# A decay mask laid out by a skewed memory-to-memory transfer instead of an addition on GpSimd

### What is the reference?

```python
g = -exp(A_log) * softplus(a + dt_bias)          # log decay of each token and value head
def step(state, inp):
    q_t, k_t, v_t, g_t, b_t = inp
    state = state * exp(g_t)
    delta = (v_t - state^T k_t) * b_t
    state = state + k_t delta^T
    return state, state^T q_t
core = scan(step)                                 # 1024 steps, 2 sequences x 32 value heads
core_n = rms_norm(core) * norm_w * silu(z)
x = layernorm(x + core_n @ Wout.T)
x = layernorm(x + x @ (ffn_weight * scale).T + bias)
```

### What was edited?

The addition and `gm` go. `g_rows` becomes 256 numbers wide: 128 values of g_sum, then 128 times -1e30, which two new transfers at the start write. For each item, a transfer from DRAM to DRAM reads row j of the mask as 129 numbers (516 bytes) beginning j numbers further into the same row and packs the rows without a gap into `g_square`. Read again with rows of 128, row j then begins with the -1e30 that ended the rows before it, so that the triangle is in place. `gr` is loaded from there with a piece of 512 bytes for each partition and unit, and ScalarE reads `gr` itself. Both transfers stand at the end of SyncE's body, behind the zeroing, the square one item ahead of the load.

```diff
-        g_rows = nc.dram_tensor("g_rows", ((ITEMS + AHEAD + 1) * U, P), F32).ap()
+        g_rows = nc.dram_tensor("g_rows", ((ITEMS + AHEAD + 2) * U, 2 * P), F32).ap()
+        g_square = nc.dram_tensor("g_square", (2, U, P * (P + 1)), F32).ap()
...
+            sp.wait_ge(in_c, 16 * 5)
+            sp.dma_start(g_rows[0:ITEMS * U, P:].rearrange("(c p) i -> p c i", p=P),
+                         never.unsqueeze(1).broadcast_to([P, ITEMS * U // P, P])).then_inc(rows_via, 16)
+            sp.dma_start(g_rows[ITEMS * U:, P:], never[0:(AHEAD + 2) * U]).then_inc(rows_via, 16)
             sp.wait_ge(pre_d, 17)
...
-            def log_decays(m, ring):
-
-                sp.dma_start(gr[:, ring], g_rows[bass.ts(m, U)].rearrange("u i -> (u i)").unsqueeze(0).broadcast_to([P, U * P])).then_inc(rows_in, 16)
-
-            log_decays(0, 0)
+            def to_square(m, ring):
+
+                rows_m = g_rows[bass.ts(m, U)]
+                sp.dma_start(g_square[ring].rearrange("u (j d) -> u j d", j=P),
+                             bass.AP(rows_m.tensor, rows_m.offset, [[2 * P, U], [1, P], [1, P + 1]])).then_inc(squared, 16)
+
+            def log_decays(ring):
+
+                sp.dma_start(gr[:, ring], g_square[ring][:, 0:P * P].rearrange("u (j i) -> j u i", j=P)).then_inc(rows_in, 16)
+
+            to_square(0, 0)
+            to_square(1, 1)
+            sp.wait_ge(squared, 32)
+            log_decays(0)
...
-                wait(sp, g_gm, masked_m)
-                sp.wait_ge(rows_in, rows_m)
-                log_decays(t + AHEAD + 1, r % 2)
...
+                sp.wait_ge(rows_in, rows_m)
+                sp.wait_ge(squared, squared_m)
+                wait(sp, a_dec, decayed_m)
+                log_decays(r % 2)
+                to_square(t + AHEAD + 2, (r + 1) % 2)
...
-                act.wait_ge(g_gm, m1 + 1)
+                act.wait_ge(rows_in, 16 * (m1 + 1))
...
-                    nc.scalar.activation(dec[:, u], gm[:, u], ACT.Exp, bias=si[:, r1, 0, u:u + 1]).then_inc(a_dec, 1)
+                    nc.scalar.activation(dec[:, u], gr[:, (r + 1) % 2, P * u:P * (u + 1)], ACT.Exp, bias=si[:, r1, 0, u:u + 1]).then_inc(a_dec, 1)
...
-                pool.wait_ge(rows_in, 16 * (m1 + 1))
-                wait(pool, a_dec, 4 * m1)
-                wait(pool, a_on, m3 + 1)
-                nc.gpsimd.tensor_tensor(gm[:], gr[:, (r + 1) % 2].rearrange("p (u i) -> p u i", u=U), bc(never, 1, U),
-                                        ALU.add).then_inc(g_gm, 1)
```

More of the change, by code:

```diff
@@ L90, in build @@
         gr = sb("gr", [P, 2, U * P])
-        gm = sb("gm", [P, U, P])
         dec = sb("dec", [P, U, P])
@@ L134, in build @@
         in_x, in_w, in_c, in_wo = sem("in_x"), sem("in_w"), sem("in_c"), sem("in_wo")
-        in_acc, lanes_in, lanes_via, blocks_out, blocks_via, outs, rows_via, rows_in, zeroed = (
-            sem(n) for n in "in_acc lanes_in lanes_via blocks_out blocks_via outs rows_via rows_in zeroed".split())
+        in_acc, lanes_in, lanes_via, blocks_out, blocks_via, outs, rows_via, rows_in, squared, zeroed = (
+            sem(n) for n in "in_acc lanes_in lanes_via blocks_out blocks_via outs rows_via rows_in squared zeroed".split())
         (p_k, p_q, p_v0, p_v1, p_z, p_ks, p_qs, p_n, p_sq, p_x, p_w, p_xo, p_y, p_py,
@@ L148, in build @@
         d_tap = [sem(f"dve_tap_{n}") for n in ("k", "q", "v0", "v1")]
-        g_gm, g_blk, g_nkr, g_nk, g_rstd, g_step = (
-            sem("pool_" + n) for n in "gm blk nkr nk rstd step".split())
+        g_blk, g_nkr, g_nk, g_rstd, g_step = (
+            sem("pool_" + n) for n in "blk nkr nk rstd step".split())
         pre, pre_a, pre_d, pre_p = sem("pre"), sem("pre_act"), sem("pre_dve"), sem("pre_pe")
@@ L213, in _ @@
             sp.dma_start(acc[:, 0], xtok[:, NC - 1]).then_inc(in_acc, 16)
+            sp.wait_ge(in_c, 16 * 5)
+            sp.dma_start(g_rows[0:ITEMS * U, P:].rearrange("(c p) i -> p c i", p=P),
+                         never.unsqueeze(1).broadcast_to([P, ITEMS * U // P, P])).then_inc(rows_via, 16)
+            sp.dma_start(g_rows[ITEMS * U:, P:], never[0:(AHEAD + 2) * U]).then_inc(rows_via, 16)
             sp.wait_ge(pre_d, 17)
-            sp.dma_start(g_rows[0:ITEMS * U].rearrange("(c p) i -> p c i", p=P), grows).then_inc(rows_via, 16)
-            sp.dma_start(g_rows[ITEMS * U:], grows[0:(AHEAD + 1) * U, 0]).then_inc(rows_via, 16)
-            sp.wait_ge(rows_via, 32)
-            def log_decays(m, ring):
-                sp.dma_start(gr[:, ring], g_rows[bass.ts(m, U)].rearrange("u i -> (u i)").unsqueeze(0).broadcast_to([P, U * P])).then_inc(rows_in, 16)
-            log_decays(0, 0)
+            sp.dma_start(g_rows[0:ITEMS * U, 0:P].rearrange("(c p) i -> p c i", p=P), grows).then_inc(rows_via, 16)
+            sp.dma_start(g_rows[ITEMS * U:, 0:P], grows[0:(AHEAD + 2) * U, 0]).then_inc(rows_via, 16)
+            sp.wait_ge(rows_via, 64)
+            def to_square(m, ring):
[8 more added lines that the diff above has]
+            log_decays(0)
             registers = []
-            count_step = (4, 16, 1, 16 * NBLK, 16, 32, 1, 1, 16, 16 * NBLK)
+            count_step = (4, 16, 1, 16 * NBLK, 16, 32, 1, 4, 16, 16 * NBLK, 16)
             def count_at(t):
                 mb = t + 2
-                return (4 * (mb + 1), 16 * mb, mb, 16 * NBLK * (mb - 1), 16 * (mb + 1), 32 * mb, t + 1, t + AHEAD, 16 * (t + AHEAD + 1), 16 * NBLK * mb)
+                return (4 * (mb + 1), 16 * mb, mb, 16 * NBLK * (mb - 1), 16 * (mb + 1), 32 * mb, t + 1, 4 * (t + AHEAD), 16 * (t + AHEAD + 1),
+                        16 * NBLK * mb, 16 * (t + AHEAD + 2))
             def body(t, r, cx, loop):
@@ L237, in body @@
                     counts = count_at(t)
-                (mt_m, lanes_m, solved_m, placed_m, lanes_via_m, via_m, read_m, masked_m, rows_m, zeroed_m) = registers if steady else counts
+                (mt_m, lanes_m, solved_m, placed_m, lanes_via_m, via_m, read_m, decayed_m, rows_m, zeroed_m,
+                 squared_m) = registers if steady else counts
                 back = steady or mb > 0
-                wait(sp, g_gm, masked_m)
-                sp.wait_ge(rows_in, rows_m)
-                log_decays(t + AHEAD + 1, r % 2)
                 if steady or mb >= 0:
@@ L286, in _ @@
             slots(sp, body)
+            sp.wait_ge(squared, 16 * (ITEMS + AHEAD + 2))
             sp.wait_ge(lanes_in, 16 * (ITEMS + AHEAD - 1))
@@ L767, in body @@
                     dve.wait_ge(pre_d, 19)
-                    dve.wait_ge(rows_via, 32)
+                    dve.wait_ge(rows_via, 64)
                 if do3:
@@ L994, in constants @@
     c[:, C_ONE:C_ONE + P] = 1
-    c[:, C_NEG:C_NEG + P] = np.where(i[:, None] > i[None, :], NEVER, 0.0)
+    c[:, C_NEG:C_NEG + P] = NEVER
     j = np.arange(BLK)
```

### What does the profiler show before the change?

How to read it: one execution, slowest core, us unless ns; L and a number is a source line. 1 busy time by engine, 2 the same in 40 slices (tenths; PEclk the granted TensorE clock), 3 DMA queues, 4 the chain that set the end, 5 groups by cost and what they waited for, 6 DMA issues and landing times.

```text
span 2420.5 us, 79972 instructions
## 1 busy us (share of the span) xinstructions
PE 2342.5 (97%) x23918; PEld 1960.2 (81%) x23918; DVE 2071.6 (86%) x5470; ACT 1806.6 (75%) x6234; POOL 1707.3 (71%) x4565
## 2 busy tenths in 40 slices
PE   4799999999999999999999999999999999999996
PEld 3588888888888888888888888888888888888885
DVE  3788888888888888888888888888888888888888
ACT  1577777777777777777777777777777777777772
POOL 0677777777777777777777777777777777777774
PEclk9999999999999999999999999999999999999998
DMA  3122222212222221221222112221222212121121
GB/s 135 44 40 54 47 50 49 51 41 47 50 50 51 45 56 37 50 51 45 56 43 57 37 45 56 44 56 42 55 41 44 56 41 58 43 54 42 41 58 38
DMA packets 406620, 120.91 MB, mean 50 GB/s; under 512 B 307064, under 2 KB 384712, under 8 KB 406344
## 3 DMA queue, kind: packets, MB, share of 16 engines
q1 hardware_dynamic: 401992, 103.76, 19.5%
q10 hardware_dynamic: 4608, 16.91, 2.2%
HBM read 71.35 MB, written 44.90 MB: 48 GB/s over the span
## 4 chain that ended last, share of the span: by engine, by line
PE 91%; ACT 4%; DVE 2%; issue 1%; DMA 1%; POOL 1%; SPq 0%; POOLq 0%; DVEq 0%; ACTq 0%
PE bank L338 20%; PE bank L332 16%; PE bank L344 10%; PE bank L424 10%; PE bank L497 9%; PE bank L468 5%; PE bank L357 3%; ACT ys L572 3%; PE bank L401 3%; PE bank L416 3%; PE bank L482 3%; PE bank L389 3%; PE bank L452 2%; PE bank L489 2%; PE bank L305 1%
## 5 line engine op out<-in xcount | busy, mean ns | idle before, releaser
L959 POOL TENSOR_TENSOR tl<-tl,prod 32x14 f32<-32x14 f32 (+6 forms) x1820 | 530.1, 291 | 142.6
L955 POOL TENSOR_TENSOR prod<-lanes,tl 32x14 f32<-32x14 f32 (+6 forms) x1820 | 508.2, 279 | 132.5
L338 PE MATMUL bank<-xw,wh 128*128 (+1 forms) x2096 | 524.1, 392 | 8.7 <-DVE mp L829 4.5
L338 PEld LDWEIGHTS bank<-xw,wh 128*128 128x128 f32 x2096 | 388.8, 191 | 77.5 <-DVE mp L829 5.4
L754 DVE SCALAR_TENSOR_TENSOR cv<-bank,wh,cv 128x256 f32<-128x256 f32 x786 | 356.0, 481 | 94.4 <-ACT cv L567 89.6
L754 DVE SCALAR_TENSOR_TENSOR ckq<-bank,wh,ckq 128x256 f32<-128x256 f32 x786 | 344.4, 479 | 32.8 <-ACT ckq L567 17.0
L567 ACT ACTIVATE ckq<-bank,wh 128x256 f32<-128x256 f32 x262 | 124.3, 474 | 248.9 <-PE bank L338 248.9
L942 POOL TENSOR_TENSOR tl<-lanes,cst 32x256 f32<-32x256 f32 x130 | 109.3, 841 | 272.4 <-DMA lanes<-m_rows 272.4
L344 PE MATMUL bank<-state,kq 128*128 128x256 f32 x1024 | 278.1, 394 | 0.9
L424 PE MATMUL bank<-xw,wh 128*128 (+1 forms) x1048 | 260.9, 390 | 0.0
L497 PE MATMUL bank<-wo,og 128*128 128x256 f32 x1032 | 244.2, 379 | 0.9 <-DVE og L836 0.9
(11 more groups left out here) (135 smaller groups left out, 5529.5 us busy)
## 6 DMA issues: line engine op xcount, KB each, us to landing
gr<-g_rows SPq DMA_DIRECT2D x132, 256.0 KB, 3.2
m_rows<-mp SPq DMA_DIRECT2D x130, 256.0 KB
mp<-cst SPq DMA_DIRECT2D x1040, 4.0 KB, 1.8
tu<-from_lanes SPq DMA_DIRECT2D x1032, 8.0 KB, 1.7
wh<-wall ACTq DMA_DIRECT2D x16, 776.0 KB, 4.5
from_lanes<-tl SPq DMA_DIRECT2D x258, 32.0 KB
lanes<-m_rows SPq DMA_DIRECT2D x130, 32.0 KB, 1.9
wo<-wout ACTq DMA_DIRECT2D x16, 256.0 KB, 2.6
```

The costliest lines, as they stand in the source:

```text
L338: last = nc.tensor.matmul(bank(g, NB, WIN), w[:, n, k, :], xw[:, cx, k, :, :], start=k == 0, stop=k == KT - 1)
L955: nc.gpsimd.tensor_tensor(part, bc(lanes[:, j, j + 1:], 2, j), bc(tl[:, 0, j, 0:j], 1, n), ALU.mult).then_inc(g_step, 1)
L959: nc.gpsimd.tensor_tensor(tl[:, 0, j + 1:, 0:j], tl[:, 0, j + 1:, 0:j], part, ALU.subtract).then_inc(g_step, 1)
```

### How fast was the old version?

| what | value |
|---|---|
| time, median of 3 runs | 2421.88 us (2420.01 to 2425.53) |
| the profiled execution | 2422.48 us, span 2420.5 us |
| TensorE matmul busy | 2342.5 us (97%) |
| VectorE busy | 2071.6 us (86%) |
| ScalarE busy | 1806.6 us (75%) |
| GpSimd busy | 1707.3 us (71%) |
| chain that ended last | PE 91%, ACT 4%, DVE 2%, issue 1%, DMA 1%, POOL 1% |
| mean granted clock of TensorE | 0.994 |
| DMA queue of SyncE | 401992 packets, 103.76 MB, 19.5% of 16 engines |

### Faster or slower?

About level: a run takes 0.25% more time than it did.

The kernel with the change takes 2427.93 us (median of 15 runs, 2425.77 to 2431.28) against 2422.03 us before (median of 15 runs, 2420.01 to 2425.53): a ratio of 1.0025, 95% interval 1.0017 to 1.0033, some 6 us slower. Its profiled execution took 2427.79 us, with a span of 2425.9 us, 5.4 us more than before.

A forecast was written before the change was run, and what follows sets the result against it. TensorE, busy 97% of the span, was taken to bound the kernel; gain 0 plus cost 0 to 0.1 us an item (0 to 13 us over 130 items) gave 2423 us, range 2414 to 2446 us.

The forecast's parts named there:

- The addition on GpSimd is off the path: GpSimd, each item: removing the 1.27 us addition only lengthens its wait for lanes, 2.1 to about 3.4 us; gain 0.
- 0 to 0.1 us an item in mid-run: SyncE's queue, each item: cost of the added skewed transfer and the load in 512-byte pieces, 0 to 13 us over 130 items.
- gap of 4.22 us: SyncE's queue: time from the load's place after the zeroing to the next store; load and skewed transfer should just fit.
- The likeness to the store: Store of 512 pieces of 512 bytes, landed after 2.32 us, taken as nearest comparable; load plus skewed transfer estimated at 3 to 4 us.
- "Cost 0" at the start: Launch start: first decays come some 4 us later, but 14 us lie between the loads' issue and the first exponential; cost 0.
- The way to slower that was named: Every item: skewed transfer overruns the gap by a microsecond, store lands late, TensorE waits 0.4 us; 2474 us in all.
- The price of a stall: TensorE, in the way to slower: a wait of 0.4 us an item counted as 130 x 0.4 on 2421.9 us.
- the side that had the smaller chance: Whole kernel: slower by over 0.2%, chance 0.30, against 0.53 for within 0.2%; faster by over 0.2% had 0.17.

### Why was the prediction right or wrong?

The main cause of the slowdown is one stall of TensorE while the software pipeline fills. In the last body before the loop the skewed transfer goes out only 2.15 us ahead of the third item's store on the same queue, and the store lands 5.3 us after its issue, where it takes 2.32 us in mid-run. SyncE waits 3.3 us for that landing before it fetches `lanes`. It then waits 0.2 us more for the write-out of the previous inverse, which had gone out behind the store and landed after 5.4 us instead of 3.3, and only then issues the placements that the loop's first body needs. TensorE stands for 3.67 us and then works at a granted clock of 0.64 for 4.73 us: the stretch takes 5.15 us longer, and TensorE leaves it 4.47 us later than before. Two runs show the cause from both sides. The kernel before, with that single transfer added, took 2427.48 us. The changed kernel, with the skewed transfers of the first seven bodies cut from 512 rows to 4 (which leaves out most of the masks of seven items), took 2421.52 us, beside 2421.82 us for the kernel before.

Point by point:

- **The addition on GpSimd is off the path: right.** GpSimd's busy time fell by 177 us, its wait for the lanes of the next inverse grew by 179 us, and an item takes 17.72 us with and without it.
- **0 to 0.1 us an item in mid-run: the cost was right, the reason was not.** When the start of each item's store is compared between the two traces, the offset moves by only 0.16 us in 122 items. But load and skewed transfer together were put at 3 to 4 us, inside a gap of 4.22 us, and they took 6.2 us, from the load's issue at 1220.18 us to about 1226.4 us, where the busy share of the DMA engines falls from 0.25 to 0.04. The load also went out earlier, 5.50 us ahead of the store, and still the transfer ran 0.7 us past the store's issue. It cost next to nothing all the same, as the store moves no bytes in its first 0.9 us, in the kernel before as well, and its bytes followed 0.2 us behind those of the transfer. That the pair just got by was luck: the prediction had no such margin in it. The likeness to the store (as many pieces of nearly the same size) hid that the store leaves on-chip memory with 128 partitions outermost, while the transfer goes from DRAM to DRAM with 4 units outermost. Exchanging the two outer dimensions of the transfer brought two of them at the start from 10.1 to 7.8 us and the kernel to 2422.42 us. In the Trainium skill, "DMA: Bandwidth & Descriptors", section "Why a DMA increments its semaphore by 16 and not by 1", the number of engines that share a transfer is the largest one up to 16 that divides the slowest dimension of both sides, so 4 here and 16 after the exchange. The traces agree: while the two transfers at the start move alone, the busy share of the 16 engines is 0.25 to 0.38, and 0.91 and more for 3 us after the exchange. A fourfold gain did not come, as the packets took about twice as long then.
- **"Cost 0" at the start: the step that failed.** Only the first load and the first exponential were looked at there, and those were indeed free: the first load went out 9.3 us later (60.85 against 51.52 us) and the first exponential started 0.7 us earlier (65.24 against 65.95). But the gap of 4.22 us was read from a body in mid-run and used for all 130. In the last body before the loop it was 1.50 us in the kernel before (load at 98.83, store at 100.33): SyncE is behind there and waits only 1.0 us for `mp` before the store, against 3.8 us in mid-run. That row was in the trace of the kernel before. With load and transfer at 6.2 us and not 3 to 4, the late store follows from it; even 3 to 4 us would not have fitted.
- **The way to slower that was named** (a store that lands late holds up lanes, inverse, placement and TensorE) was right as a mechanism but hit once and not 130 times, and by a shorter path: not through the next inverse, but because SyncE, held for 3.3 us by the store, comes late to the placements of the previous one. So the time was 6 us up and not 52.
- **The price of a stall** was counted as its length. It is more: 3.70 us of wait and 1.45 us at the lower clock. In the Trainium skill, "TensorE: Matmul & The Clock Gate", section "What's actually happening": "the default state is throttled, and activity releases the throttle." The trace agrees, with a granted clock of 1.00 in this work before the change and 0.64 after the idle time.

The time of 2423 us was forecast as the likeliest, within 0.2% of the kernel before; measured was +0.25% [0.17%, 0.33%], inside the range of 2414 to 2446 us, on the side that had the smaller chance. The range held although the size of the transfer and the filling of the pipeline were both misjudged.

Left open: the last 0.7 us between the items 3 and 7 were not taken apart, and why issuing the transfer ahead of the zeroing in every body left 2424.27 us is not known. Some launches of the kernel before are also some 3 us longer than its median (3 of 27 at 2424.7 to 2425.5 us); no trace of these was kept, so whether they hold the same kind of stall is open.

### What carries over to other kernels?

Read the gap for an added transfer in each phase, the filling of a pipeline above all, and not from one body in mid-run; the body in which the queue waits least decides. When a loss is small, subtract the start of the same instruction, item by item, between two traces: it shows at once whether a cost is paid once or in every item. Before a transfer is called like another, compare both sides' memories and outermost dimensions, not its bytes alone.

### What did the runs show of the hardware that was not expected?

Two transfers of 512 pieces of 516 bytes, DRAM to DRAM, took 10.1 us with the dimension of 4 outermost, at a busy share of the 16 DMA engines of 0.25 to 0.38, and 7.8 us with that of 128 outermost, at a share of 0.91 and more for 3 us.

What stands behind such a transfer on the same queue pays for it when it follows closely: at 2.15 us the store of 256 KB had landed after 5.3 us, at 4.76 us after 2.32, since it moves no bytes in its first 0.9 us. The write-out, two transfers of 32 KB, had landed after 5.4 us instead of 3.3. One issue of a placement took 1.56 us, and 1.60 us in the kernel before with one transfer added; the longest in the kernel before was 0.77 us and the median 0.43.
